# Attention over double steps with one ring of seven PSUM banks and an exponential per head

### What does this kernel compute?

```python
def _L0_attn_b_ref(x, Wqkv, bqkv, Wr, br):        # h = 16 heads, hd = 16, w = 128
    qkv = (x @ Wqkv.T + bqkv).reshape(b, s, h, 3 * hd)
    q, k, v = jnp.split(qkv, 3, axis=-1)           # then (b, h, s, hd)
    content = jnp.einsum('bhik,bhjk->bhij', q, k) / scale
    offsets = jnp.clip(idx[None, :] - idx[:, None], -w, w) + w
    rp = jnp.einsum('bhik,rk->bhir', q, Wr) + br
    pos = jnp.take_along_axis(rp, offsets, axis=-1)
    attn = jax.nn.softmax(content + pos, axis=-1)
    out = jnp.einsum('bhij,bhjk->bhik', attn, v)
```

### What was edited?

The scores of each head now get a bank of their own, taken from one rotation with the maxima, tables and rows: seven banks for everything but `o_bank` (three before attention proper starts, the four of the scores alone in the last pair). A bank is the one used longest ago, and its use waits for the reader of its use before. TensorE transposes the windows of two steps and both heads in one run at each even step. The exponential is one instruction per head, so the counts of its semaphores double. Tables move from odd to even steps, ScalarE's copy of `o_bank` and TensorE's `outputs` to step 2, and the values to the ends of odd steps.

```diff
@@ -1132,48 +1132,63 @@
 
         return (n + 1, s + MLEAD) if s + MLEAD < STEPS else (n + 2, s + MLEAD - STEPS)
 
-    VALUES = {(4, 1): (0, 0), (6, 3): (0, 1), (8, 3): (0, 2), (10, 3): (0, 3), (12, 3): (0, 4), (14, 2): (0, 5),
-              (15, 3): (0, 6), (0, 3): (-1, NTI - 1)}
+    VALUES = {1: ((-1, 7),), 5: ((0, 0),), 7: ((0, 1),), 9: ((0, 2),), 11: ((0, 3),), 13: ((0, 4), (0, 5)), 15: ((0, 6),)}
 
     def plan_banks(self):
 
-        self.at = {}
-        for n in range(-2, self.chip.npairs + 1):
+        chip = self.chip
+        ring, scores = (chip.tab_bank, *chip.mx_bank), tuple(chip.bank[i] for i in (0, 1, 4, 5))
+        self.banks, self.prior, last, used = {}, {}, {}, []
+
+        def take(item, allowed):
+            free = [b for b in allowed if b not in used]
+            bank = free[0] if free else min(allowed, key=used.index)
+            if bank in used:
+                used.remove(bank)
+            used.append(bank)
+            self.banks[item], self.prior[item], last[id(bank)] = bank, last.get(id(bank)), item
+
+        self.banks.update((("table", 0, i), (chip.o_bank, chip.tab_bank)[i % 2]) for i in range(NTI))
+        for n in range(-2, chip.npairs + 1):
+            allowed = ring if n < 0 else scores + ring if n < chip.npairs - 1 else scores
             for s in range(STEPS):
                 p, w = self.max_of(n, s)
                 if n == -2 and p != 0:
                     continue
                 if s in self.TURNS and self.on(n + 1):
-                    self.at["row", n + 1, self.TURNS.index(s)] = len(self.at)
-                if s % HP == 1 and self.on(n + 2):
-                    self.at["table", n + 2, s // HP] = len(self.at)
+                    take(("row", n + 1, self.TURNS.index(s)), allowed)
+                if s % HP == 0 and self.on(n + 2):
+                    take(("table", n + 2, s // HP), allowed)
+                if s % HP == 0 and self.on(n):
+                    for t in (s, s + 1):
+                        for hh in (1, 0):
+                            take(("scores", n * STEPS + t, hh), allowed)
                 if self.on(p):
                     for hh in range(HP):
-                        self.at["max", p * STEPS + w, hh] = len(self.at)
-        self.order = list(self.at)
+                        take(("max", p * STEPS + w, hh), allowed)
+        self.first = next(iter(self.prior))
+        self.tables_ahead = sum(("table", 0, i) not in self.prior for i in range(NTI))
 
     def bank_of(self, *item):
 
-        chip = self.chip
-        if item not in self.at:
-            return (chip.o_bank, chip.tab_bank)[item[2] % 2]
-        return (chip.tab_bank, *chip.mx_bank)[self.at[item] % 3]
+        return self.banks[item]
 
     def wait_bank(self, pe, *item):
 
-        if item not in self.at:
+        if item not in self.prior:
             wait_pos(pe, self.tab_taken, item[2] - 1)
             return
-        k = self.at[item]
-        if k == 0:
-            pe.wait_ge(self.tab_taken, item[2])
-        if k < 3:
+        if item == self.first:
+            pe.wait_ge(self.tab_taken, self.tables_ahead)
+        if self.prior[item] is None:
             return
-        kind, a, b = self.order[k - 3]
+        kind, a, b = self.prior[item]
         if kind == "max":
             pe.wait_ge(self.mx_done, a * HP + b + 1)
         elif kind == "table":
             pe.wait_ge(self.tab_taken, a * NTI + b + 1)
+        elif kind == "scores":
+            pe.wait_ge(self.exp_done, a * HP + (HP - b))
         else:
             pe.wait_ge(self.mrow_set, a * 2 + b + 1)
 
@@ -1342,18 +1357,19 @@
 
             act.wait_ge(self.ffn.x_done, self.chip.nu)
         for s in range(STEPS):
-            if s == 1 and self.on(n - 1):
+            if s == 2 and self.on(n - 1):
                 act.wait_ge(self.av_done, n * NTI)
                 act.activation(self.os[:], self.chip.o_bank[:], ACT.Identity).then_inc(self.o_copied, 1)
             if n < 0 and s == SELECT_AT:
                 self.act_select(act, n + NSL)
-            if s % HP == 1 and self.on(n + 2):
+            if s % HP == 0 and self.on(n + 2):
                 take_table(n + 2, s // HP)
             if self.on(n):
-                act.wait_ge(self.st_ready, n * STEPS + s + 1)
-
                 wait_pos(act, self.av_done, n * NTI + (s - PTS) // 2 + 1)
-                act.activation(self.pt[:, s % PTS, :], self.chip.st[s % 2][:], ACT.Exp).then_inc(self.exp_done, 1)
+                for at, hh in enumerate((1, 0)):
+                    act.wait_ge(self.st_ready, (n * STEPS + s) * HP + at + 1)
+                    act.activation(self.pt[:, s % PTS, hh * CH:(hh + 1) * CH], self.bank_of("scores", n * STEPS + s, hh)[:],
+                                   ACT.Exp).then_inc(self.exp_done, 1)
             yield
 
 
@@ -1491,25 +1507,27 @@
         def turn_windows(s, hh):
 
             jt, half = s // 2, s % 2
+            self.wait_bank(pe, "scores", n * STEPS + s, hh)
+            bank = self.bank_of("scores", n * STEPS + s, hh)
             for at, i in enumerate(alternate(jt, half)):
-                w0, col = (jt - i + 1) * P, hh * CH + (i // 2) * P
-                pe.matmul(chip.st[s % 2][:, col:col + P], self.win[n % NSL][:, i, hh, w0:w0 + P], chip.ident[:],
+                w0, col = (jt - i + 1) * P, (i // 2) * P
+                pe.matmul(bank[:, col:col + P], self.win[n % NSL][:, i, hh, w0:w0 + P], chip.ident[:],
                           is_transpose=True, start=(at == 0), stop=False, skip_group_check=True)
 
         def scores(s, hh):
 
 
             jt, half = s // 2, s % 2
-            q, k, st = qs[n % NQ], ks[n % NSL], chip.st[s % 2]
+            q, k, bank = qs[n % NQ], ks[n % NSL], self.bank_of("scores", n * STEPS + s, hh)
             cut = len([i for i in range(half, NTI, 2) if i < jt])
             runs = [(v, ta, tb) for v, ta, tb in ((RIGHT, 0, cut), (LEFT, cut, NT)) if ta < tb]
             for at, (v, ta, tb) in enumerate(runs):
                 r0 = hh * HB
-                mm = pe.matmul(st[:, hh * CH + ta * P:hh * CH + tb * P].rearrange("p (t c) -> p t c", c=P),
+                mm = pe.matmul(bank[:, ta * P:tb * P].rearrange("p (t c) -> p t c", c=P),
                                k[r0:r0 + ROWS, v, jt * P:(jt + 1) * P],
                                q[r0:r0 + ROWS, :].rearrange("p (t two c) -> p two t c", two=2, c=P)[:, half, ta:tb, :],
                                start=False, stop=True, skip_group_check=True)
-                if hh == 0 and at == len(runs) - 1:
+                if at == len(runs) - 1:
                     mm.then_inc(self.st_ready, 1)
                 yield
 
@@ -1540,7 +1558,7 @@
             if jt == 0:
                 pe.wait_ge(self.v_loaded[p % NSL], (p // NSL + 1) * 16)
                 wait_pos(pe, self.att_done, p * 2)
-            pe.wait_ge(self.exp_done, p * STEPS + 2 * jt + 2)
+            pe.wait_ge(self.exp_done, (p * STEPS + 2 * jt + 2) * HP)
             x = 2 * jt % PTS
             for hh in range(HP):
                 for q2 in range(2):
@@ -1560,39 +1578,32 @@
                     mm = pe.transpose(chip.o_bank[:, to * P:(to + 1) * P], self.os[:, src * P:(src + 1) * P], chip.ident[:])
             mm.then_inc(self.out_ready, 1)
 
-        def values_here(s, place):
-            if (s, place) in self.VALUES:
-                d, jt = self.VALUES[s, place]
-                if self.on(n + d):
-                    values(n + d, jt)
-
         if n == 0:
             self.pe_before_scores(pe)
         for s in range(STEPS):
             p, w = self.max_of(n, s)
             if s in self.TURNS and self.on(n + 1):
                 turn_maxima(n + 1, self.TURNS.index(s))
-            if s % HP == 1 and self.on(n + 2):
+            if s % HP == 0 and self.on(n + 2):
                 table(n + 2, s // HP)
-            if self.on(n):
+            if s % HP == 0 and self.on(n):
                 if s == 0:
                     pe.wait_ge(self.mrow_set, n * 2 + 2)
-                wait_pos(pe, self.exp_done, n * STEPS + s - 1)
-                for hh in range(HP):
-                    turn_windows(s, hh)
-            values_here(s, 1)
+                for t in (s, s + 1):
+                    for hh in (1, 0):
+                        turn_windows(t, hh)
+            if s == 2 and self.on(n - 1):
+                outputs(n - 1)
             if self.on(p):
                 if (p, w) == (0, 0):
                     self.pe_before_maxima(pe)
                 side_by_side(maxima(p, w, 0), scores(s, 1) if self.on(n) else ())
-                values_here(s, 2)
                 side_by_side(scores(s, 0) if self.on(n) else (), maxima(p, w, 1))
             elif self.on(n):
                 side_by_side(scores(s, 1), scores(s, 0))
-                values_here(s, 2)
-            values_here(s, 3)
-            if s == 2 and self.on(n - 1):
-                outputs(n - 1)
+            for d, jt in self.VALUES.get(s, ()):
+                if self.on(n + d):
```

(10 more changed lines are left out.)

### Where does the old version spend its time?

The page is one execution under the profiler, slowest core; times in us unless marked ns, Lnnn a source line. Parts: engine busy times, 40 slices in busy tenths (PEclk is TensorE's granted clock), DMA queues, the critical chain, the costliest instruction groups (busy, mean ns, idle before and its releaser), DMA issues.

```text
span 735.3 us, 13723 instructions; the slowest of 8 cores (730.0 to 735.3 us)
## 1 busy us (share of the span) xinstructions
PE 655.0 (89%) x4592; PEld 310.1 (42%) x4592; DVE 577.1 (78%) x1650; ACT 450.4 (61%) x573; POOL 256.5 (35%) x348
## 2 busy tenths in 40 slices
PE   2478799886888999999999999999999999999885
PEld 1145456553422444444344344444444434334553
DVE  2557868786677988888888888878878888884795
ACT  2726354432432677777777777777777777668442
POOL 2321321204622334434434444434434434212431
PEclk9879889997956999999999999999999999999988
DMA  8401002021797878678788778778788678500011
GB/s 205 135 2 60 0 29 91 29 90 40 176 298 227 222 250 246 189 237 233 192 240 235 186 228 229 209 234 234 203 230 223 195 246 217 177 1 1 1 58 57
DMA packets 100907, 116.78 MB, mean 159 GB/s; under 512 B 8736, under 2 KB 94052, under 8 KB 100836
## 3 DMA queue, kind: packets, MB, share of 16 engines
q1 hardware_dynamic: 100836, 115.90, 55.4%
HBM read 69.42 MB, written 46.40 MB: 158 GB/s over the span
## 4 chain that ended last, share of the span: by engine, by line
PE 61%; DVE 9%; issue 4%; ACT 2%; POOL 1%; DVEq 0%; ACTq 0%
PE o_bank L1548 17%; PE st L1496 11%; PE mx_bank L1485 8%; PE st L1508 6%; PE tab_bank L1485 5%; PE mx_bank L1526 3%; DVE parts L1413 3%; PE st L127 2%; DVE biased L1410 2%; PE o_bank L1560 1%; PE tab_bank L1526 1%; PE mx_bank L171 1%; PE mx_bank L1534 1%; DVE res L378 1%; POOL late L314 1%
## 5 line engine op out<-in xcount | busy, mean ns | idle before, releaser
L1356 ACT ACTIVATE late<-st 128x1024 f32<-128x1024 f32 x256 | 259.9, 1024 | 89.6 <-PE st L1508 87.3
L1413 DVE TENSOR_REDUCE parts<-mx_bank 128x1 f32<-128x512 f32 (+3 forms) x321 | 159.4, 505 | 27.3 <-PE mx_bank L1485 27.1
L1320 POOL TENSOR_TENSOR early<-early 128x256 f32<-128x256 f32 x128 | 79.8, 623 | 256.7 <-ACT early L1338 256.5
L1508 PE MATMUL st<-early 55*128 55x128 f16 (+3 forms) x896 | 157.1, 288 | 0.0
L1548 PE MATMUL o_bank<-late,early 128*32 128x512 f32 x1024 | 136.4, 604 | 0.6 <-issue 0.5
L1485 PE MATMUL mx_bank<-early 55*128 55x512 f16 (+3 forms) x435 | 118.0, 335 | 5.4 <-DVE parts L1413 4.9
L1413 DVE TENSOR_REDUCE parts<-tab_bank 128x1 f32<-128x512 f32 (+2 forms) x191 | 95.1, 498 | 7.3 <-PE tab_bank L1485 6.4
L1323 POOL TENSOR_TENSOR early<-early 128x256 f32<-128x256 f32 x128 | 93.2, 728 | 10.0
L1496 PE MATMUL st<-ident,early 128*128 128x128 f32 x484 | 85.9, 281 | 1.4 <-ACT late L1356 0.8
L1485 PE MATMUL tab_bank<-early 55*128 55x512 f16 (+3 forms) x269 | 75.6, 328 | 3.9 <-DVE parts L1413 3.3
L1496 PEld LDWEIGHTS st<-ident,early 128*128 128x128 f32 x484 | 56.5, 141 | 33.5 <-issue 21.7
(11 more groups left out here) (176 smaller groups left out, 951.5 us busy)
## 6 DMA issues: line engine op xcount, KB each, us to landing
early<-scr_tab SPq DMA_DIRECT2D x88, 384.0 KB, 4.8
scr_tab<-early SPq DMA_DIRECT2D x128, 256.0 KB, 3.6
late<-scr_tab SPq DMA_DIRECT2D x40, 384.0 KB, 4.7
early<-scr_k SPq DMA_DIRECT2D x96, 64.0 KB, 4.0
scr_v<-late SPq DMA_DIRECT2D x4, 1024.0 KB, 5.1
early<-scr_v SPq DMA_DIRECT2D x16, 256.0 KB, 4.9
early<-in_x SPq DMA_DIRECT2D x4, 512.0 KB, 6.2
scr_tab<-early SPq DMA_DIRECT2D x2, 1024.0 KB, 6.8
```

The costliest lines, as they stand in the source:

```text
L1320: pool.tensor_tensor(self.step[:], self.above[:].unsqueeze(1).to_broadcast([P, HP, P]), tail[:, :, P - 1:P].to_broadcast([P, HP, P]), ALU. ...
L1356: act.activation(self.pt[:, s % PTS, :], self.chip.st[s % 2][:], ACT.Exp).then_inc(self.exp_done, 1)
L1413: dve.tensor_reduce(dst[:, kh:kh + 1], cols(far), AX_X, ALU.max, negate=True).then_inc(self.mx_done, 1)
L1508: mm = pe.matmul(st[:, hh * CH + ta * P:hh * CH + tb * P].rearrange("p (t c) -> p t c", c=P), k[r0:r0 + ROWS, v, jt * P:(jt + 1) * P], q[r ...
```

### How long did it take before?

| | before |
|---|---|
| median of three runs | 742.48 us (738.29 to 743.01) |
| the profiled execution: own time | 737.1 us |
| its span, slowest core | 735.3 us |
| busy in the span: PE, DVE, ACT, POOL | 655.0, 577.1, 450.4, 256.5 us |
| busy in 430 to 530 us, attention: PE, DVE, ACT, POOL | 98.57, 85.48, 75.48, 40.44 us |
| granted TensorE clock in 430 to 530 us | 1.00 |
| DMA share and rate in 430 to 530 us | 0.77, 220 GB/s |

### What did the forecast say?

TensorE was taken to set the pace in attention, busy over 98%. Savings of 0.20 us over 120 double steps, 24 us, less 3 us for the last pair, took 742 to about 722 us, range 702 to 745.

### Did it help?

New time over old: 1.0269, so slower.

The changed kernel takes 762.22 us (median of four runs, 760.02 to 763.03) against 742.40 us (738.29 to 743.01) for the kernel before in the same session: a ratio of 1.0269, 95% interval 1.0217 to 1.0321. It is slower by about 20 us. In the experiments further down, single dies ran at a lower granted clock in many executions, so only the times of executions are given there in which the two dies stayed within 1% of each other and the whole within 1.5% of the kernel's fastest. Beside the times, this text compares cores whose granted clock was 1.00 in the stretch, by the exponentials that they get through in 300 us.

A forecast was written before the change was run, and what follows sets the result against it.

The forecast's parts named there:

- one run of four or more transposes in place of two runs: TensorE, attention stage: one run of transposes per double step in place of two saves 0.10 us.
- an exponential per head fits beside ScalarE's other work: ScalarE: four exponentials and a table copy come to 2.4 us a double step, so the second instruction per step fits.
- the second saving: Maxima waiting for VectorE to free a bank: estimated 0.15 us a double step, of which seven banks save 0.10 us.
- the sum: Whole kernel: 0.20 us over 120 double steps is 24 us, less 3 us, so 742 becomes about 722 us.
- It just fits: Transposes needing the previous double step's last exponential: it ends about 2.1 us after first scores; TensorE fills 2.3 us.
- The last pair: End of attention, with four banks only: may lose 3 us.
- The strongest way to slower: Serial 0.59 us exponentials, 3.6 us chain through transposes, TensorE idle each double step: about 757 us; any slower result 0.15.

### Why the prediction of a gain was wrong

I forecast 722 us, faster with a chance of 0.68. The kernel takes 762.2 us against 742.4 us, 1.0269 times as long. The main cause: TensorE waits, in each double step, for the exponential of that double step's first scores before it may write the last maximum. A double step uses nine PSUM banks, seven are in rotation, and the last maximum, seven uses after the first scores, falls on their bank. With that one maximum left out, a pair of heads took 27.3 us; with an equal maximum left out that does not wait so, 28.9 us, as in the changed kernel itself. The kernel before took 27.9 us.

- That one run of four or more transposes in place of two runs saves 0.10 us a double step was right and even small: TensorE spent 6.99 us a pair on transposes before and 5.91 us after, 0.135 us a double step.
- That an exponential per head fits beside ScalarE's other work was right: the kernel before with this part alone got through 345 heads in 300 us where it had 344.
- The step that failed was the second saving, 0.10 us a double step, by which the maxima would lose most of their wait for VectorE "with seven banks in rotation". The wait for VectorE did fall, from 27.9 to 7.1 us of idle weight loads in 300 us, but a wait for ScalarE took its place in the same maxima, 43.6 us, and the scores and maxima rose from 10.12 to 12.15 us a pair: a loss of 0.25 us a double step where a gain of 0.10 us stood in the sum. Without the longer runs of transposes this saving is of about the size forecast: with seven banks and the windows turned step by step, scores and maxima fell from 10.12 to 9.42 us a pair, 0.09 us a double step, of which the transposes took back 0.04 us. The sum added the two savings as if they were independent. I followed the ring for the transposes alone and did not go through the nine uses one by one.
- "It just fits" was said of the other new dependence, transposes on the last exponential of the double step before. In the changed kernel it is in the chain of waits once a pair; elsewhere the wait of the maximum delays TensorE first. Without the last maximum it comes out: 39% of that kernel's chain from 400 to 440 us is the exponential, and the pair stops at 27.3 us. That kernel also has a quarter less work on maxima, so even without the main fault the double step would have brought at most about 0.5 us a pair, not the 1.6 us (eight times 0.20) of the sum.
- The last pair, which has four banks alone, was put at 3 us more; on core 3 it took 23.6 us in place of 19.1 us from its first values to its last, 4.5 us. Together with 1.09 us for each of 14 pairs (28.92 us against 27.83 us from the first values of one pair to those of the next), 15.2 us, this is nearly all of the measured loss of 20 us.
- The strongest way to slower was given as 757 us. It came near the time partly by luck: it had serial exponentials at 0.59 us and the chain through the last of them to the next transposes, 3.6 us a double step. The chain of the changed kernel has 3.46 us from one exponential to the next, but the waiting instruction is a maximum and the exponential is the first one, and the exponentials do overlap (three in 1.57 us).

What the seven banks are worth without the double step was shown by turning the windows step by step again with all else kept: 27.3 us a pair, 738.15 us in one execution against 746.19 to 747.35 us before. That kernel has the same nine uses of seven banks in a double step, but the odd step's transposes stand between the first scores and the last maximum, and the maxima's waits for exponentials fell from 43.6 to 7.8 us in 300 us. Moving the odd step's maxima behind the values took the wait for the exponential away and put one for VectorE in its place: 780.01 and 783.23 us. Giving the scores four banks of their own in the double step gave 773.03 and 775.90 us, with maxima that wait for VectorE. Neither another sharing of the banks nor a later place of the maxima made the double step pay.

The Trainium skill, page "Perfetto Trace Analysis", section "Optimization Strategy", says that the same gap repeating on the engine that ought to be saturated can mean that there is too little SBUF or PSUM for the next tile. The trace agrees: 82 waits of the maximum in 83 double steps, up to 0.8 us each. It also shows that the order of the uses has a part in it, as step by step the same seven banks leave 35 such waits of at most 0.3 us.

### What carries over to other kernels?

When a rotation of buffers is shared by several kinds of use, write down one period of uses in program order and go through them one by one: with more uses in a period than buffers, each use past the number of buffers needs the reader of a use in its own period. Whether that costs time depends on what stands between the two: count the reader's chain (here 0.7 us from the scores to the end of their exponential) against the work that the engine still has before the later use. Grouping work into longer runs takes buffers earlier and leaves less such work in between, so it can cost more in waits (here 1.6 us a pair) than it saves in fixed times (1.08 us). A wait that is covered by moving work should be counted again at every other engine that the moved work feeds.

### What did the runs show of the hardware?

Splitting an activation was cheaper than the lengths of its instructions suggest: 128x512 exponentials last 0.60 us each, but two in a row took 1.08 us and three 1.57 us, where one of 128x1024 lasts 1.02 us; two halves and one whole cost ScalarE nearly the same. The Trainium skill, page "ScalarE: Activation LUTs", section "What ACT_TABLE_LOAD costs", gives 186 ns and 0.833 ns per element for an activation with immediate scale and bias, and an overlap of about 93 ns between neighbours. An estimate by that page is 612 ns for 512 elements, 1039 ns for 1024, and starts of the shorter ones 0.52 us apart. The trace has 603 ns, 1024 ns and starts 0.48 to 0.49 us apart: the lengths agree within 2%, and the overlap is larger here, 0.11 to 0.13 us.

The pair is a sharper measure than the time. From first values to first values over 14 pairs, the eight cores of the changed kernel agree on 28.92 us, and those of the kernel before have 27.83 us but for one with 27.93 us, while the executions of the unchanged kernel that are given here lie between 738.29 and 754.39 us in three sessions. One profiled execution of each was enough to tell two kernels apart that differ in one maximum, at 27.3 and 28.9 us a pair.
